# A vision block on one core: bursts spread over the first pass, projection one pair later, routing in the other pairs, fp16 halves for q, k and v

## The chip, the cores and the metric

The kernel runs on one core of one Trainium2 chip. The metric is the device time of one execution in microseconds, lower is better. TensorE (PE) multiplies, VectorE (DVE) and ScalarE (ACT) do elementwise work, GpSimd (POOL) does small work and indirect transfers, SyncE (SP) issues most of the other transfers.

## The reference

The program computes one block over 8 sequences of 512 tokens and a class token (4104 rows of 256 values).

```python
h = einsum('bhid,oi,od->bho', x, weighted_sum, weight)         # token mixing
h = concatenate([cls_tok, h], axis=1)
n = layernorm(h)
q, k, v = split(n @ w_qkv.T + b_qkv)                            # 16 heads of 16
p = softmax(einsum('bnhd,bngd->bnhg', q, k) * C**-0.5)          # heads attend to heads of the same token
h = h + reshape(einsum('bnhg,bngd->bnhd', p, v)) @ w_out.T + b_out
n = layernorm(h)
router = softmax(n @ W_router); the 2 best of 8 experts, renormalised
h = h + sum_e weight_e * ((silu(n @ W_gate_e + b) * (n @ W_up_e + b)) @ W_out_e + b)
```

Attention is over the 16 heads of one token, so each token is independent there. All values are fp32 in the reference.

## The kernel before

The program has three stages: `attend_stage` (the first pass: tokens, attention, output projection, routing), `expert_stage` (40 steps of 256 gathered rows) and `combine_stage`. The change touches the first alone.

The first pass takes 33 tiles of 128 rows, grouped by twos into **pairs**: pair 0 is the class tile alone, pair g is tiles 2g-2 and 2g-1, up to pair 16. A loop `for i in range(-1, LAST + 2)` (LAST is 17) is written out once for each engine, and the order of calls in it is the order in that engine's queue. Each engine works its queue strictly in order and waits on semaphores. In iteration i:

- the bursts (8 of 4 blocks each, `bursts_of(i)`) of pair i run: `logits` (PE) writes two bursts to the two L banks, `largest` (DVE) takes their maxima, `turn_max` (PE) transposes these once all eight are there, `split_max` (DVE) splits them, SP stores them (`store_max`), `keyed` (PE) makes the logits again with the maximum taken off, `exponent` (ACT) and `values` (PE) follow. `keyed(p + 1)` needs both banks, so it waits for both exponents of the step before it.
- pair i+1 is normalised already; `transpose_z1` (PE) and `copy_z1t` (ACT) turn it, `queries`, `keys` and `make_v` (PE) make q, k and v, `high` (ACT), `low` and `reorder` (DVE) and twelve SP transfers stage q and k.
- pair i+2 is begun: `tokens` (PE, 8 matmuls of fp32 for a tile), `copy_h` (ACT), `layer_stats` (DVE), `root` (POOL), `layer_norm` (DVE). I call its two tiles A and B.
- older tiles go through `transpose_att`, `project` and `residual` (output projection, two tiles of `att_tiles(i)`), then an iteration later through `second_norm`, `transpose_z2`, `route` on PE and `copy_rl` on DVE (router logits, `z2_tiles(i)`). `project` and `route` write the same bank as `keys` (KY_BANK), so each waits until the one before is read; `project` waits on `rl_read`, which `copy_rl` gives.
- in every second iteration a group of four tiles is routed: DVE `route`, `weights_of`, `slots_of`, PE `ranking` into Z1T_BANK, POOL `scatter` (8 indirect transfers). The next `transpose_z1` writes Z1T_BANK too, so it waits for `rank_read`, given by the second operation of `slots_of`.
- an expert's gate and up weights are split into fp16 halves on the way: even iterations `weight_size` (DVE) and `weight_max` (POOL), odd ones `weight_scale`, `split_high` (ACT) and `split_low` (DVE).

Of the kernel before, what the change touches and what calls it, by code (L numbers as in the profile page):

```python
# [17 lines left out]
P = 128  # L18
# [126 lines left out]
def att_tiles(i):  # L145

    j = i - 3
    return [] if j < 0 or i > LAST else [2 * j, 2 * j + 1] if i < LAST else list(range(2 * j, NT))


def z2_tiles(i):

    j = i - 4
    return [] if j < 0 else [2 * j, 2 * j + 1] if i <= LAST else list(range(2 * j, NT))
# [7 lines left out]
def routed_in(i):  # L162

    if i == LAST + 1:
        return [B - 1, B]
    return [(i - 5) // 2] if i >= 5 and i % 2 else []
# [47 lines left out]
def attend_stage(nc, banks, kept, x_t, cls, tok_w, tok_ws, w_qkv, b_qkv, w_o, b_o, w_router, w_gu, h, att_dram,  # L214
# [9 lines left out]
    with ExitStack() as ctx:  # L224
# [22 lines left out]
        wqk = sb("wqk", [P, KC, 2, 2, P])  # L247
        wv = sb("wv", [P, KC, C])
# [11 lines left out]
        mags = sb("mags", [P, 2, 3, 2])  # L260
        qk_scale = sb("qk_scale", [P, 4, 2])
# [6 lines left out]
        z1t = sb("z1t", [P, KC, 2 * P])  # L268
# [8 lines left out]
        vs = sb("vs", [P, 2, C])  # L277
        vb = sb("vb", [P, 2, VCOLS])
# [56 lines left out]
        stats_done, eps_added, rstd_done, z1_done = sem("stats_done"), sem("eps_added"), sem("rstd_done"), sem("z1_done")  # L335
        z1t_done, z1t_copied = sem("z1t_done"), sem("z1t_copied")
# [201 lines left out]
        def _(pool):  # L538
# [33 lines left out]
            pool.memset(half[:, :], -0.5).then_inc(filled, 1)  # L572
            pool.memset(qs1[:, :, :], 0.0).then_inc(staged, 1)
# [16 lines left out]
            pool.tensor_copy(id16[:, :], id32[:, :]).then_inc(cast, 1)  # L590
# [15 lines left out]
        def _(act):  # L606
# [12 lines left out]

            def copy_z1t(g, tau):  # L620
# [3 lines left out]
                src = Z1T_BANK[:, 0:KC * P].rearrange("p (c m) -> p c m", c=KC)  # L624
# [48 lines left out]
            act.wait_ge(masks_stored, 16 * 4)  # L673
            for i in range(-1, LAST + 2):
# [6 lines left out]
                if i >= 1 and i % 2 and (e := i // 2) < E:  # L681
                    split_high(e)
                if early:
                    high(i + 1, 0, QV_BANK, q_done, q_high, q_stacked)
                    high(i + 1, 1, KY_BANK, k_done, k_high, k_stacked)
                for n in z2s[0:TPB]:
                    row_high(n)
                for n in z2s[0:2]:
                    copy_z2t(n)
# [6 lines left out]
                for n in ahead[0:1] if i >= 0 else []:  # L696
                    copy_h(n)
                for g in routed_in(i):
                    router_exp(g)
# [918 lines left out]
```

## Time and profile before

| what | us |
|---|---|
| median of 3 runs | 1058.82 (1051.25 to 1059.13) |
| profiled execution | 1048.48 |
| its span, first to last instruction | 1046.2 |
| first pass, to the first transpose of the expert stage | 625.0 |
| iteration 8 (even), start of its queries to the next | 29.86 |
| iteration 9 (odd), the same | 33.25 |

The times are those of one core. The profiled execution's own time is 2.3 us over its span; the median lies 10.3 us above it.

### The profile page before, as it was taken

How to read it: one execution, taken by the hardware profiler on the slowest of the kernel's cores; microseconds unless marked ns; L12 is line 12 of the kernel's file. 1: busy time of each engine (PE TensorE's matmuls, PEld its weight loads, DVE VectorE, ACT ScalarE, POOL GpSimd, SP SyncE). 2: the span in 40 equal slices, each digit the busy share in tenths (PEclk: the TensorE clock that was granted, in tenths of full speed). 3: DMA queues.
4: the chain of work that ended last, by engine and by line, in shares of the span. 5: the costliest groups of instructions: out<-in, count | busy, mean ns of one | idle time of the engine just before them, and what ended most of it. 6: DMA issues, size and time to landing. Idle time of an engine off the chain costs nothing. (4 is left out here: it accounts for less than half of the span.)

```text
span 1046.2 us, 20839 instructions
## 1 busy us (share of the span) xinstructions
PE 877.0 (84%) x6430; PEld 721.7 (69%) x6431; DVE 533.5 (51%) x1285; ACT 365.6 (35%) x695; POOL 206.4 (20%) x303
## 2 busy tenths in 40 slices
PE   4779999998989989899767519999999999999910
PEld 3557777776777867677546308888888888888810
DVE  5476766776768677676643332223233323233326
ACT  1123333433343433433322214444444444444400
POOL 2010101130412214022030431122222112222110
PEclk9789999999999999999776658999999999999965
DMA  5546463453635447353442145632111111111039
GB/s 173 143 105 174 111 189 77 125 172 106 213 92 156 124 117 213 96 150 75 89 165 91 41 164 216 213 110 62 52 50 55 55 51 57 51 58 52 13 116 366
DMA packets 143542, 123.97 MB, mean 118 GB/s; under 512 B 82968, under 2 KB 118079, under 8 KB 140272
## 3 DMA queue, kind: packets, MB, share of 16 engines
q1 hardware_dynamic: 132256, 101.97, 33.9%
q0 software_dynamic: 6976, 16.89, 4.6%
q10 hardware_dynamic: 4240, 4.20, 1.1%
q8 instruction: 41, 0.67, 0.3%
q14 instruction: 29, 0.24, 0.1%
HBM read 68.72 MB, written 42.58 MB: 106 GB/s over the span
## 5 line engine op out<-in xcount | busy, mean ns | idle before, releaser
L1457 DVE SCALAR_TENSOR_TENSOR hid<-bank,bu,sg 128x256 f32<-128x256 f32 x160 | 77.4, 484 | 210.9 <-ACT sg L1415 210.9
L1479 PE MATMUL bank<-zt,gu 128*128 128x256 f16 x640 | 175.9, 275 | 1.3 <-ACT zt L1430 1.3
L1481 PE MATMUL bank<-zt,gu 128*128 128x256 f16 x640 | 175.8, 275 | 0.0
L1480 PE MATMUL bank<-zt,gu 128*128 128x256 f16 x640 | 175.8, 275 | 0.0
L1490 PE MATMUL bank<-down,hid 128*128 x640 | 159.9, 383 | 0.0
L1415 ACT ACTIVATE sg<-bank,bg,inv_scale 128x256 f32<-128x256 f32 x160 | 90.2, 563 | 179.8 <-PE bank L1481 150.7
L1394 POOL DMA_INDIRECT expert_out<-yw,zg x80 | 78.8, 985 | 303.9 <-ACT yw L1423 291.7
L806 PE MATMUL bank<-vb,gu 128*128 128x96 f32 x1026 | 137.6, 285 | 0.5 <-ACT gu L644 0.5
L841 PE MATMUL bank<-gu 128*128 128x256 f32 x512 | 126.2, 387 | 12.7 <-DVE gu L1187 11.7
L806 PEld LDWEIGHTS bank<-vb,gu 128*128 128x128 f32 x1026 | 129.3, 199 | 6.9 <-issue 1.5
L1490 PEld LDWEIGHTS bank<-down,hid 128*128 128x128 f32 x640 | 112.2, 190 | 11.4
L841 PEld LDWEIGHTS bank<-gu 128*128 128x128 f32 x512 | 93.8, 192 | 25.8 <-DVE gu L1187 11.4
L1035 DVE TENSOR_REDUCE nmx<-bank 128x4 f32<-128x512 f32 (+1 forms) x129 | 82.6, 682 | 29.4 <-PE bank L762 29.0
L644 ACT ACTIVATE gu<-bank,att_scale 128x512 f32<-128x512 f32 (+1 forms) x129 | 81.3, 681 | 42.8 <-PE bank L762 42.8
L762 PE MATMUL bank<-gu 56*128 56x128 f16 (+1 forms) x1026 | 53.5, 225 | 39.2 <-DVE nmx L1035 22.9
L762 PEld LDWEIGHTS bank<-gu 56*128 56x128 f16 (+1 forms) x1026 | 30.3, 97 | 75.3 <-DVE nmx L1035 28.5
L1480 PEld LDWEIGHTS bank<-zt,gu 128*128 x640 | 63.1, 99 | 15.3
L563 POOL DMA_INDIRECT routed<-zx,slot x66 | 65.3, 989 | 31.0 <-issue 22.3
L1479 PEld LDWEIGHTS bank<-zt,gu 128*128 x640 | 63.1, 99 | 11.9 <-issue 3.1
L1481 PEld LDWEIGHTS bank<-zt,gu 128*128 x640 | 63.1, 99 | 7.7
L1154 DVE COPY gu<-zg 128x2048 f16<-128x2048 f16 x34 | 67.2, 2020 | 0.0
L1447 DVE SCALAR_TENSOR_TENSOR ye<-bank,inv_scale,bd 128x256 f32<-128x256 f32 x80 | 35.0, 480 | 62.2 <-PE bank L1490 62.2
(161 smaller groups left out, 1006.3 us busy)
## 6 DMA issues: line engine op xcount, KB each, us to landing
gu<-in_x_t SPq DMA_DIRECT2D x32, 512.0 KB, 6.5
zg<-hl SPq DMA_DIRECT2D x204, 64.0 KB
zg<-routed SPq DMA_DIRECT2D x40, 258.0 KB, 2.7
down<-in_w_gu SPq DMA_DIRECT2D x8, 1024.0 KB, 7.3
gu_halves<-gu SPq DMA_DIRECT2D x8, 1024.0 KB, 5.1
gu<-gu_halves SPq DMA_DIRECT2D x8, 1024.0 KB, 5.6
eo<-expert_out SPq DMA_DIRECT2D x8, 1024.0 KB, 13.9
v_dram<-vs SPq DMA_DIRECT2D x34, 128.0 KB, 3.2
```

The costliest lines, as they stand in the source:

```text
L644: act.activation(prob[:, x % PR, :, :].rearrange("p j m -> p (j m)")[:, 0:cols], L_BANK[x % 2][:, 0:cols], ACT.Exp, scale=att_scale[:, :]) ...
L762: last[tau] = pe.matmul(L_BANK[(x + tau) % 2][:, j * P:(j + 1) * P], left[r, s, k, :], right[r, s, k, :], start=True, stop=True)
L806: last = pe.matmul(dst, prob[:, x % PR, j, :], pair, start=True, stop=True)
L841: last = pe.matmul(H_BANK[:, 0:C], xs[:, n % XR, c * P:(c + 1) * P], wtok[:, c, :], start=c == 0, stop=c == XC - 1)
L1035: dve.tensor_reduce(nmx[:, at_:at_ + blocks], L_BANK[x % 2][:, 0:blocks * P].rearrange("p (j m) -> p j m", j=blocks), AX.X, ALU.max, negat ...
L1394: pool.indirect_dma_start(out=expert_out[:, :], out_offset=bass.IndirectOffsetOnAxis(ap=zg[:, s, t, ROW - 1:ROW].bitcast(U32), axis=0), in ...
L1415: act.activation(sg[:, c, :], GU_BANK[c][:, 0:TR], ACT.Silu, scale=inv_scale[:, bass.ds(e, 1)], bias=bg[:, bass.ds(e * MC + c, 1)]).then_i ...
L1457: dve.scalar_tensor_tensor(hid[:, s % 2, c, :], GU_BANK[c][:, TR:2 * TR], bu[:, bass.ds(e * MC + c, 1)], sg[:, c, :], ALU.add, ALU.mult).t ...
L1479: pe.matmul(dst, hi, z_hi, start=k == 0, stop=False)
L1480: pe.matmul(dst, hi, z_lo, start=False, stop=False)
L1481: last = pe.matmul(dst, lo, z_hi, start=False, stop=k == KC - 1)
L1490: last = pe.matmul(Y_BANK[t][:, 0:C], hid[:, s % 2, c, t * P:(t + 1) * P], down[:, bass.ds(e * (MC * C) + c * C, C)], start=c == 0, stop=c ...
```

## The change

**Orders.** `att_tiles(i)` begins at i = 4 where it began at 3, takes four tiles in iteration 16 and the last five in 17; `z2_tiles(i)` is `att_tiles(i - 1)` and so has four tiles in 17. Routing moves from the odd iterations 5 to 17 to the even ones 6 to 16, and 17. On PE a pair's four `logits` are spread over the first part of the iteration among `keys`, `tokens` of A, `make_v` and `tokens` of B; the first output projection stands between `turn_max` and `keyed`; both `make_v` stand ahead of `keyed`. On DVE the two `residual` calls are taken apart, and `weight_size` and the parts of routing are placed among the `reorder`s. On ACT `split_high` goes behind the four `high`s, and `router_exp` behind the second exponent.

**Halves.** z1 is split into two fp16 halves: `z1_halves` (ACT, high) and `z1_rest` (DVE, low). `transpose_z1` turns four fp16 blocks for a tile where it turned two of fp32, and `copy_z1t` copies 512 fp16 values a partition where it copied 256 of fp32. The q, k and v weights are scaled and split at the start; each fp32 matmul of q, k and v becomes three fp16 ones (high by high, high by low, low by high).

```diff
 def att_tiles(i):
-    j = i - 3
-    return [] if j < 0 or i > LAST else [2 * j, 2 * j + 1] if i < LAST else list(range(2 * j, NT))
+    j = i - 4
+    if j < 0 or i > LAST:
+        return []
+    return list(range(2 * j, 2 * j + (4 if i == LAST - 1 else 2))) if i < LAST else list(range(2 * j + 2, NT))
 def z2_tiles(i):
+    return att_tiles(i - 1)
 def routed_in(i):
+    if i >= LAST:
+        return [B - 2] if i == LAST else [B - 1, B]
+    return [(i - 6) // 2] if i >= 6 and i % 2 == 0 else []
...
# scalar, queue of an iteration
+            def z1_halves(n):
+                u = nth(n)
+                act.wait_ge(z1_done, u + 1)
+                wait(act, z1t_done, u - 1)
+                act.activation(z1h[:, u % 2, 0:C], z1[:, u % 2, :], ACT.Copy).then_inc(z1_high, 1)
-                if i >= 1 and i % 2 and (e := i // 2) < E:
-                    split_high(e)
+                if i == -1:
+                    for n in pair_of(1):
+                        z1_halves(n)
                 if early:
                     high(i + 1, 0, QV_BANK, q_done, q_high, q_stacked)
                     high(i + 1, 1, KY_BANK, k_done, k_high, k_stacked)
+                if i >= 1 and i % 2 and (e := i // 2) < E:
+                    split_high(e)
...
# tensor
                 for k in range(KC):
-                    last = pe.matmul(QV_BANK[:, c * 2 * P:(c + 1) * 2 * P], wqk[:, k, 0, c, :], z1t[:, k, :], start=k == 0, stop=k == KC - 1)
+                    dst = QV_BANK[:, c * 2 * P:(c + 1) * 2 * P]
+                    pe.matmul(dst, wqk[:, k, 0, 0, c, :], z1t[:, k, :], start=k == 0, stop=False)
+                    pe.matmul(dst, wqk[:, k, 0, 0, c, :], z1t[:, KC + k, :], start=False, stop=False)
+                    last = pe.matmul(dst, wqk[:, k, 0, 1, c, :], z1t[:, k, :], start=False, stop=k == KC - 1)
...
                 for c in range(2):
                     if early:
                         keys(i + 1, c, y_before, rl_before)
+                for n in ahead[0:1]:
+                    tokens(n, 0, 2)
+                logits_of(1)
+                for n in ahead[0:1]:
+                    tokens(n, 2, XC)
                 logits_of(2)
...
+                if early:
+                    make_v(i + 1, 0)
+                for n in z2s[0:1] if i < LAST else []:
+                    transpose_z2(n)
+                for n in ahead[1:2]:
+                    tokens(n, 0, 2)
+                logits_of(3)
+                for n in z2s[1:2] if i < LAST else []:
+                    transpose_z2(n)
+                for n in ahead[1:2]:
+                    tokens(n, 2, 5)
                 if todo:
                     turn_max(i)
+                for n in atts[0:1] if full else []:
+                    transpose_att(n)
+                for n in ahead[1:2]:
+                    tokens(n, 5, XC)
+                if i < LAST and z2s:
                     route(z2s, y_before, k_now)
...
                 else:
-                    keyed(i, 0)
+                    for n in atts[0:1]:
+                        project(n, k_now, rl_now)
+                    for n in atts[1:2]:
+                        transpose_att(n)
                     if early:
                         make_v(i + 1, 1)
+                    keyed(i, 0)
                     for p in range(NB // 2):
                         if p + 1 < NB // 2:
                             keyed(i, p + 1)
-                        if p == 1:
+                        if p == 2:
                             for g in routed_in(i):
-                                ranking(g)
+                                ranking(g, i)
                         values(i, 2 * p, todo[2 * p])
+                        for n in atts[p + 1:p + 2]:
+                            project(n, k_now, rl_now)
                         values(i, 2 * p + 1, todo[2 * p + 1])
+                        for n in atts[p + 2:p + 3]:
+                            transpose_att(n)
...
# vector, queue of a full iteration behind copy_rl
+                    for n in atts[0:1]:
+                        residual(n)
                 for n in ahead[1:2]:
                     layer_stats(n)
                     layer_norm(n)
                 if early:
                     copy_v(i + 1, 1)
+                if i >= 1 and i % 2 and (e := i // 2) < E:
+                    split_low(e)
+                if full:
+                    for g in routed_in(i):
+                        route(g)
+                    for n in atts[1:2]:
+                        residual(n)
+                if i >= 0 and i % 2 == 0 and (e := i // 2) < E:
+                    weight_size(e)
...
                     reorder(i + 1, qs1, q_stacked, qst, q_ordered)
+                if full:
+                    for g in routed_in(i):
+                        weights_of(g)
+                    for n in ahead[0:1]:
+                        z1_rest(n)
                 if early:
                     reorder(i + 1, ks1, k_stacked, kst, k_ordered)
                 if full:
-                    for n in atts:
+                    for n in atts[2:]:
                         residual(n)
+                    for n in ahead[1:2]:
+                        z1_rest(n)
                     for g in routed_in(i):
                         slots_of(g)
```

## Rows read from the trace of the kernel before

**Rows 1.** Stretches: us; busy us of PE, PEld, DVE, ACT, POOL; clock; DMA.
```profile
274.97:304.83 29.86, 28.62 (x216) 23.16 (x216) 20.84 (x41) 11.33 (x24) 9.33 (x13) 1.00 0.46 131
304.83:338.08 33.25, 29.33 (x223) 23.56 (x223) 25.13 (x76) 13.34 (x26) 5.34 (x13) 1.00 0.56 151
176.96:495.96 319.00, 289.91 (x2191) 233.62 (x2191) 229.92 (x576) 123.50 (x250) 73.50 (x125) 1.00 0.50 138
90.70:116.51 25.81, 24.44 (x189) 19.67 (x190) 20.10 (x40) 8.21 (x16) 1.96 (x5) 1.00 0.46 131
```
**Rows 2.** Waits of PE from 177 to 500: us, times, longest.
```profile
PE bank L762 <- DVE nmx L1035: 12.5, 10, 1.5
```
**Rows 3.** Timeline of PE in iteration 8: start, duration, group, idle before it.
```profile
274.97 1.99 PE L814 MATMUL bank<-z1t,wqk 128*128 128x256 f32 x8
...
283.27 0.27 PE L780 MATMUL bank<-id,nmx 128*32 128x128 f32 x1 [0.24 <-DVE nmx L1035]
...
287.09 1.05 PE L866 MATMUL bank<-wr,z2t 128*128 128x128 f32 x8
...
289.81 0.40 PE L762 MATMUL bank<-gu 58*128 58x128 f16 x8
...
291.56 0.40 PE L762 MATMUL bank<-gu 58*128 58x128 f16 x8 [0.29 <-ACT gu L644]
...
297.74 0.28 PE L851 MATMUL bank<-bo_parts,ones 3*128 3x256 bf16 x1
...
303.94 0.41 PE L749 MATMUL bank<-id,z 128*128 128x128 f32 x2 [0.56 <-ACT z1t L627]
```
**Rows 4.** Timeline of PE in the expert stage: fp16 matmuls of 256 columns.
```profile
706.10 0.27 PE L1479 MATMUL bank<-zt,gu 128*128 128x256 f16 x1
...
707.41 0.27 PE L1479 MATMUL bank<-zt,gu 128*128 128x256 f16 x1
```
**Rows 5.** Timeline of ACT at the end of iteration 8.
```profile
300.48 1.14 ACT L657 ACTIVATE zx<-zx 128x512 f16<-128x512 f16 x2
...
303.42 0.38 ACT L627 ACTIVATE z1t<-bank 128x256 f32<-128x256 f32 x1 [1.80 <-PE bank L749]
```
**Rows 6.** Timeline of DVE in iteration 8.
```profile
287.09 0.76 DVE L1091 SCALAR_TENSOR_TENSOR zx<-z,zx 128x256 f16<-128x256 f32 x2
...
292.10 0.41 DVE L1021 TENSOR_SCALAR z<-h,mv,rstd 128x256 f32<-128x256 f32 x1 [1.00 <-POOL rstd L546]
...
299.12 0.42 DVE L1072 TENSOR_TENSOR h<-bank,h 128x256 f32<-128x256 f32 x1 [2.40 <-PE bank L853]
```
**Rows 7.** Timeline of DVE in iteration 9: route, split_low, weights_of, slots_of.
```profile
320.45 0.37 DVE L1103 MAX8 top<-rl 128x8 f32<-128x8 f32 x4
...
322.21 2.34 DVE L1172 SCALAR_TENSOR_TENSOR gu<-down,gmax,gu 128x2048 f16<-128x2048 f32 x1
324.48 0.18 DVE L1125 TENSOR_REDUCE total<-ex 128x4 f32<-128x32 f32 x1
...
335.97 0.17 DVE L1143 TENSOR_TENSOR count<-bank,count 128x8 f32<-128x8 f32 x1
```
**Rows 8.** Timeline of PE in iteration 1.
```profile
72.90 0.27 PE L780 MATMUL bank<-id,nmx 128*32 128x128 f32 x1 [0.41 <-DVE nmx L1035]
...
78.57 0.40 PE L762 MATMUL bank<-gu 58*128 58x128 f16 x8 [0.22 <-DMA gu<-mxs]
```
**Rows 9.** Timeline of POOL at the end of iteration 8.
```profile
305.31 0.25 POOL L552 TENSOR_SCALAR rstd<-mv 128x1 f32<-128x1 f32 x1 [7.03 <-issue]
```
**Rows 10.** Timeline of DVE at the start of the pass.
```profile
30.47 0.41 DVE L1021 TENSOR_SCALAR z<-h,mv,rstd 128x256 f32<-128x256 f32 x1 [1.00 <-POOL rstd L546]
```
**Rows 11.** Timeline of PE in iteration 17.
```profile
564.35 1.56 PE L866 MATMUL bank<-wr,z2t 128*128 128x128 f32 x8 [0.56 <-ACT z2t L612]
```
**Rows 12.** Stretches of iteration 15, as in Rows 1.
```profile
500.66:503.50 2.84, 0.40 (x8) 0.22 (x8) 1.29 (x3) 2.84 (x7) 0.00 (x0) 1.00 0.00 1
503.50:510.30 6.80, 5.11 (x25) 4.08 (x25) 4.50 (x11) 0.78 (x3) 0.00 (x0) 0.50 0.41 97
```

More of the change, by code:

```diff
@@ L162, in routed_in, with units_until @@
 def routed_in(i):
-    if i == LAST + 1:
-        return [B - 1, B]
-    return [(i - 5) // 2] if i >= 5 and i % 2 else []
+    if i >= LAST:
+        return [B - 2] if i == LAST else [B - 1, B]
+    return [(i - 6) // 2] if i >= 6 and i % 2 == 0 else []
+def units_until(i):
+    return sum(len(units_of(z2_tiles(q))) for q in range(i))
 def group_of(g):
@@ L745, in transpose_z1 @@
                 u = nth(n)
-                pe.wait_ge(z1_done, u + 1)
+                pe.wait_ge(z1_low, u + 1)
                 wait(pe, z1t_copied, u)
-                for c in range(KC):
-                    last = pe.transpose(Z1T_BANK[:, c * P:(c + 1) * P], z1[:, u % 2, c * P:(c + 1) * P], id32[:, :])
+                for c in range(2 * KC):
+                    last = pe.transpose(Z1T_BANK[:, 0:KC * P].bitcast(F16)[:, c * P:(c + 1) * P], z1h[:, u % 2, c * P:(c + 1) * P], id16[:, :])
                 last.then_inc(z1t_done, 1)
@@ L1212, in _ @@
             layer_norm(CLS)
+            z1_rest(CLS)
+            for k in range(KC):
+                chain.link(dve.tensor_scalar(worder.rearrange("p (g d) -> p g d", g=NH), raw[:, k, 2 * C:].rearrange("p (d g) -> p g d", g=NH),
+                                             up[:, 2:3], None, ALU.mult))
+                chain.link(dve.tensor_copy(wv[:, k, 0, :], worder))
+                last = dve.tensor_tensor(wv[:, k, 1, :], worder, wv[:, k, 0, :], ALU.subtract)
+                chain.link(last) if k == 0 else last.then_inc(v_ready, 1)
             for n in pair_of(1):
@@ L1256, in _ @@
                     row_low(n)
-                for g in routed_in(i):
-                    route(g)
-                    if i > LAST:
+                full = len(todo) == NB
+                if not full:
+                    for g in routed_in(i):
+                        route(g)
                         weights_of(g)
                         slots_of(g)
-                if i >= 0 and i % 2 == 0 and (e := i // 2) < E:
-                    weight_size(e)
-                if i >= 1 and i % 2 and (e := i // 2) < E:
-                    split_low(e)
-                for g in routed_in(i) if i <= LAST else []:
-                    weights_of(g)
+                else:
+                    for n in atts[0:1]:
+                        residual(n)
                 for n in ahead[1:2]:
```

150 lines of the change are left out of this document (75 added, 75 removed).

## The prediction

> **What bounds the kernel now.** I read the page first: PE is busy in nine tenths of almost every slice of the first pass, at the full clock. Then the stretches by iteration. An even iteration takes 29.86 us, an odd one 33.25, both at the full 2.4 GHz, and PE's busy time differs by only 0.7 us between them [rows 1]: PE carries both, and the odd ones add idle time. Ten iterations, 5 to 14, take 319.0 us; less five even ones of 29.86, the odd ones average 33.9. The waits of PE show where: 12.5 us of waits of `logits` for `largest`, 2.5 for each odd iteration [rows 2]; ACT runs `split_high` ahead of `high`, and DVE's `low` ahead of the next `largest` waits for it. Last the timelines, engine by engine, since a queue in order can wait where busy shares show nothing. Behind the pass comes a latency-bound tail, then the expert stage, which the diff leaves alone.
>
> **The change, step by step.** The span is 1046.2 us, 2.3 us of the profiled 1048.5 lie around it. Below, zero is the start of `turn_max`.
>
> *Halves.* A group of eight fp32 passes of 256 columns takes 1.99 us with the last one's end [rows 3], some 0.22 a pass. Twelve fp16 matmuls of 256 columns start over 1.31 us, 706.10 to 707.41 [rows 4]. q, k and v of a pair: 24 passes, 5.2 us, become 36, 3.9: **-1.3 us** for a pair on PE (to -1.8 if the handover between groups is counted in). The transposes stay as they are (four blocks of one pass for two of two). But `copy_z1t` now copies 512 values: two such copies take 1.14 us, 0.6 each, against 0.38 for 256 [rows 5]. Both copies lie between PE and its next work (0.56 us idle for one [rows 3]), so **+0.5 us** a pair (0 to 0.6). The Trainium skill (ScalarE: Activation LUTs, What ACT_TABLE_LOAD costs) says an ACTIVATE costs a fixed part and 0.833 ns an element, for fp32 and bf16 alike. By bytes the copies would stay at 0.38 us and this term would be nothing; Rows 5 agree with the page.
>
> *`project` moved ahead of `keyed`.* DVE is busy from `turn_max` until `row_low` ends at 287.85, 4.6 us after 283.27 [rows 3, 6]: `split_max`, `low`, the statistics of A, `copy_v`, 0.7 us of waiting for POOL, the norm, `row_low`. `copy_rl` is behind all that, and `project` waits for it: PE may start it at 4.7. PE arrives after `turn_max` 0.1, a transpose 0.25, six passes of tokens 1.3 and `route` 0.9 (287.09 to the next group) [rows 3], at 2.6. So a **new wait of 2.1 us** in every iteration from 5 on. Before, `project` stood seven microseconds behind `route` and this was hidden.
>
> *`make_v` moved ahead of `keyed`.* From `keyed(0)` to `keyed(1)` are 1.75 us [rows 3]: two exponents. `make_v` filled 1.1 of it. With nothing there, **+1.1 us idle** a pair.
>
> *`max_stored`.* In iteration 1 `keyed` got its DMA 5.67 us after `turn_max`, with a wait of 0.22 [rows 8]. From iteration 5 on PE arrives at 6.85 and pays nothing (the 2.1 us above cover it). In iterations 1 to 3 there is no projection and PE arrives at 2.2: a wait of 3.1 (2.8 to 3.5), where tokens stood before.
>
> *An iteration now.* From queries to `turn_max`, PE in order: q, k 2.6; tokens 16 + 10 passes 5.6; three logits groups 1.0; `make_v` 0.65; two transposes 0.5; handovers 0.6: 11.0 us, no wait left for `largest` (each pair of maxima takes 1.3 us and has over 2). Behind it: `project` from 4.7, a transpose, `make_v`, `keyed(0)` 6.85, `keyed(1)` 8.6, and the rest of before, from 291.56 to the first of the two transposes 0.94 ahead of 303.94 [rows 3], 11.4, less one projection 1.2 and two transposes 0.5: the next `transpose_z1` at 18.35. Two transposes and copies to the queries: 1.83 before, 2.4 now. **Odd: 11.0 + 18.35 + 2.4 = 31.8 us**, against 33.9.
>
> *Even iterations now carry routing.* DVE follows `project`: y is read 1.4 us after it starts (297.74 to 299.12 [rows 3, 6]), 6.1; `residual` 1.1, 7.2; statistics of B 0.6, the wait for POOL 1.0 [rows 6], norm and `copy_v` 0.75, 9.6; route 320.45 to 322.21, 1.8 [rows 7], 11.4; second `residual` 12.5; `weight_size` 2.2, 14.7; `reorder` 2.0, 16.7; `weights_of`, eight small operations from 324.48, 1.3 [rows 7]; `z1_rest` 0.35 (as `row_low` [rows 6]), 18.3; `reorder` 2.0, `z1_rest` 0.35, 20.6; two operations of `slots_of` (to 335.97 + 0.17 [rows 7]) 0.4: `rank_read` at 21.0, transposes at 21.1. PE was ready at 18.8, `ranking` 0.45 included. **Even: 11.0 + 21.1 + 2.4 = 34.5 us**, against 29.9. In odd iterations `split_low` (2.3) is the only long one in this chain, and it ends by 17.5, unseen.
>
> POOL: `weight_max` now comes behind a later `weight_size`, 14.7; after it POOL needed 7.03 us until its next `root2` [rows 9], so both are ready by 24.0 and `second_norm` comes at 24.1. I cost it at nothing, with 0.1 us of cover; 0 to 1 us. The scatters move to the odd iterations' start and end ahead of `root` there. The Trainium skill (GPSIMD Engine Reference, Instruction dispatch) puts the first call of freshly loaded code at some 6 us. With 6 in place of 7.03 the cover would be 1.1 us and the sum the same. SP's transfers keep their order and fit.
>
> *Start.* Until now `high` of pair 0 came at once. Now ACT takes the two `z1_halves` of pair 1 first, which need the norm at 30.47 + 0.41 [rows 10]; the twelve transfers of q and k, serial on SP, start later by some 6 us, of which their old wait for `low` absorbs half: **+3** (2 to 5).
>
> *Tail.* Iteration 17 turns and routes four tiles where it did two: one more `route` of 1.56 us [rows 11] and its copies, **+2.5** (0 to 4). Iterations 15 and 16: the stalls for `largest` go, routing moves to 16 where DVE is idle: **-4** (-7 to -1).
>
> **Sum**, clock as before: five even (6 to 14) 5 x 4.6 = +23; five odd (5 to 13) 5 x -2.1 = -10.5; iterations 1 and 2, 28.5 against 25.8 [rows 1], +5.5; 3 and 4, which lose a projection and get the new waits, -2.5; start +3, tail +2.5, 15 and 16 -4. Together **+17 us**.
>
> **The clock.** Behind 2.84 us with 0.4 of work (and a wait to 504.3), PE's clock fell from 2.4 to 1.2 GHz for 6.8 us [rows 12]; with the odd iterations' waits as they are it stayed up [rows 1]. Two places now look like the first: after an even iteration 2.3 us idle, a transpose, 0.9 idle, a transpose and one group, 0.6 idle; and in iterations 1 to 3 3.1 idle, 0.3 work, 1.4 idle. A half-rate stretch of 6.8 us does 3.4 us of work less; part of it falls on idle time, so I take half, 1.7, for each (0 to 3.4). Eight places: **+13**. Sum +30.
>
> **The rivals.**
> - *The clock stays up.* The nearest rows are one stall longer than these. Then +17: 1076 us in the measure of the median.
> - *VectorE keeps up.* This one is faster. If `rl_read` came by 2.6 instead of 4.7 and `slots_of` by 18.8 instead of 21.0, PE would be the bound in all iterations: odd 29.7, even 30.2. That takes 10 x 2.1 and 5 x 2.3 off the 17, and with the clock up gives -15: 1043. It decides at 2.6 us from `turn_max` to the read. Against it: 4.6 us of DVE's queue is measured; for it: 0.7 of this is a wait, and A's tokens now end well before.
> - *The clock falls at `project` too*, 2.1 us idle in eleven iterations at about 1.7 more: +19, 1107.
> - *Half of the new waits.* If the read takes half as long and one of the three late DVE steps hides, the sum is near nothing: 1059. That the halves don't cut PE's work would be 17 x 1.3 = 22 us worse, but Rows 4 leave little room.
>
> **How the numbers follow.** Chances: forecast 0.40, clock up 0.25, VectorE keeps up 0.14, clock at `project` 0.11, half 0.10. The likeliest is +30 on the median of 1058.8: 1088 us. The range, 1050 to 1112, takes in all but the VectorE case and the worst of the last. Under 1% is about what a measurement of this kernel can't tell from no change. Faster comes from the VectorE case, 0.14; the same from the half case and the low end of clock up, 0.13; slower the rest, 0.73.
>
> **What would show it.** Even iterations near 34.5 us and odd ones near 31.8 from queries to queries; in them `project` waiting about 2 us for `rl` (L1096 of before), `keyed` 1.4 for the exponents; `transpose_z1` waiting for `count` some 2 us behind even iterations; no wait of `logits` for `nmx`; granted clock below 1.0 behind even iterations. It is wrong if even iterations stay near 30: then a DVE step that I took as queued ahead is not, or `project` didn't wait.

## The result and the profile after

The changed kernel takes 1105.2 us, the median of four runs (1102.9 to 1107.0), against 1055.0 (1049.5 to 1059.1) for the kernel before beside it: a ratio of 1.0466, 95% interval 1.0416 to 1.0515. It is slower, as forecast, and by more: +50 us on the medians where +30 was forecast. The 1105 us lie inside the range of 1050 to 1112. The profiled span grew by 56.3 us, from 1046.2 to 1102.5, and the mean granted clock went from 0.922 to 0.877.

First the line of the page with the clock granted to PE, in 40 equal slices of the span (9 is 90% or more of full speed), before and after.

```profile
PEclk9789999999999999999776658999999999999965
```
```profile
PEclk9877688899899998989966755999999999999965
```

Before, the digit is 9 from the fourth slice to the nineteenth, where iteration 14 ends. Now ten of the first twenty slices are below 9. The end of the pass was low before too. Then the stretches, with the columns of [rows 1]: iterations 1 to 4 together, iteration 2, iterations 5 (odd), 7 (odd) and 8 (even), and 5 to 14 together.

```profile
71.27:212.30 141.03, 120.83 (x835) 100.14 (x835) 79.39 (x153) 41.81 (x76) 9.95 (x18) 0.79 0.39 108
106.20:144.01 37.81, 30.81 (x205) 25.61 (x206) 21.25 (x42) 9.31 (x18) 2.99 (x5) 0.73 0.17 37
212.30:243.45 31.15, 27.14 (x231) 22.22 (x231) 22.45 (x49) 14.51 (x27) 8.10 (x12) 1.00 0.64 173
277.83:313.99 36.16, 32.13 (x231) 25.40 (x232) 22.71 (x49) 14.39 (x27) 16.10 (x20) 0.86 0.69 209
313.99:347.77 33.78, 28.08 (x240) 22.83 (x240) 24.55 (x72) 12.62 (x27) 3.63 (x5) 0.98 0.21 44
212.30:552.88 340.58, 293.79 (x2351) 236.98 (x2351) 236.28 (x596) 135.14 (x270) 90.70 (x117) 0.94 0.45 126
```

And iterations 1 to 4 of the kernel before:

```profile
62.79:176.96 114.17, 106.87 (x799) 85.48 (x797) 79.07 (x156) 40.46 (x76) 9.17 (x23) 0.98 0.49 133
```

The 56.3 us lie so. Up to the queries of iteration 1: 71.3 against 62.8, +8.5. Iterations 1 to 4: 141.0 against 114.2, +26.9. Iterations 5 to 14: 340.6 against 319.0 [rows 1], +21.6. All behind: 549.6 against 550.2, -0.6. On PE, iterations 5 and 7 run the same matmuls with the same waits (iteration 7 has eight scatters on POOL besides); one has the clock at 1.00 and takes 31.15 us, the other 0.86 and 36.16. So I estimate that of the 21.6 us in iterations 5 to 14 a quarter is length at full clock and the rest the clock: 5 x 31.15 + 5 x 33.78 is 324.7, 5.7 above before, and 15.9 us are left.

The clock stood at 0.50, which is 1.2 GHz, in one stretch inside each of iterations 1 to 4 (10.2 to 20.5 us long), and in an earlier one that ended at 73.2. In iterations 5 to 14 it did so in twelve stretches of 3.4 us and from 551.1 on. Five of these thirteen begin within 1.8 us of the end of an even iteration (278.0, 346.3, 414.5, 486.2, 551.1). The other eight lie inside an iteration; in those PE was busy from end to end. The first of the five:

```profile
278.00:281.40 3.40, 3.40 (x18) 2.43 (x17) 1.99 (x7) 0.84 (x2) 2.18 (x5) 0.50 0.76 186
```

The waits of PE in iterations 5 to 14 (us, times, longest), which answer to [rows 2]. The wait of the logits (L795 here) for `largest` is gone. The waits for `rl` and, ahead of the queries, for `z1t` (L848) are new. Three grew: the exponents' `gu` from 2.9 us in all to 13.6, `z1t` ahead of the second transposes from 5.7 to 7.8, `count` from 3.1 to 7.0.

```profile
PE bank L893 <- DVE rl L1141: 14.0, 10, 1.5
PE bank L795 <- ACT gu L661: 13.6, 10, 1.4
PE bank L782 <- ACT z1t L644: 7.8, 10, 0.8
PE bank L782 <- DVE count L1188: 7.0, 5, 1.9
PE bank L848 <- ACT z1t L644: 3.4, 10, 0.4
```

The timeline of PE in iteration 8, as [rows 3] (start, duration, group, idle before it), shows them in their places: `turn_max` at 324.77, `route`, a wait for `copy_rl` ahead of `project`, `make_v`, `keyed(0)`, a wait for the exponents, and at the end a wait for `slots_of` ahead of `transpose_z1`.

```profile
324.77 0.27 PE L813 MATMUL bank<-id,nmx 128*32 128x128 f32 x1
...
326.71 1.13 PE L908 MATMUL bank<-wr,z2t 128*128 128x128 f32 x8
329.23 0.28 PE L893 MATMUL bank<-bo_parts,ones 3*128 3x256 bf16 x1 [1.39 <-DVE rl L1141]
...
331.37 0.40 PE L795 MATMUL bank<-gu 58*128 58x128 f16 x8
333.13 0.40 PE L795 MATMUL bank<-gu 58*128 58x128 f16 x8 [1.35 <-ACT gu L661]
...
345.32 0.40 PE L782 MATMUL bank<-id,z1h 128*128 128x128 f16 x4 [1.89 <-DVE count L1188]
346.49 0.58 PE L782 MATMUL bank<-id,z1h 128*128 128x128 f16 x4 [0.78 <-ACT z1t L644]
```

In iteration 2 there is one that the prediction did not have. PE's timeline there:

```profile
116.73 0.27 PE L813 MATMUL bank<-id,nmx 128*32 128x128 f32 x1
116.84 1.46 PE L883 MATMUL bank<-gu 128*128 128x256 f32 x6
122.81 0.37 PE L871 MATMUL bank<-wv,z1t 128*128 128x256 f16 x1 [4.51 <-DVE vs L1094]
...
126.14 0.61 PE L795 MATMUL bank<-gu 58*128 58x128 f16 x8 [1.35 <-ACT gu L661]
```

The second `make_v` needs `copy_v` of the first, and that stands on DVE behind 3.1 us of work that splits the output bias (L117 to L122), once, in this iteration:

```profile
118.49 0.27 DVE L117 CAST bo_parts<-bo 3x256 bf16<-3x256 f32 x1
...
120.63 0.98 DVE L122 SCALAR_TENSOR_TENSOR bo_parts<-bo_parts,id 3x256 bf16<-3x256 bf16 x2
...
122.20 0.47 DVE L1094 SCALAR_TENSOR_TENSOR vs<-bank,inv_v,bv 128x256 f32<-128x256 f32 x1
```

At the start DVE waits for the maximum over the partitions (timeline of DVE), which came at 13.07 us on POOL before and comes at 19.49 now:

```profile
19.94 0.16 DVE L1242 TENSOR_TENSOR qk_scale<-mags 128x3 f32<-128x3 f32 x1 [4.54 <-POOL mags L590]
```

### The profile page after: what moved, and what is told of

Same layout as the page of the kernel before. It is cut to its first block and busy times, and to the rows that moved or that the text cites. A ratio compares the mean times of both kernels' runs of the same rounds, so it can differ in the third digit from the quotient of the medians.

```text
span 1102.5 us, 21488 instructions
## 1 busy us (share of the span) xinstructions
PE 897.7 (81%) x6700; PEld 739.7 (67%) x6701; DVE 554.9 (50%) x1333; ACT 384.9 (35%) x728; POOL 242.6 (22%) x303
## 5 line engine op out<-in xcount | busy, mean ns | idle before, releaser
L839 PE MATMUL bank<-vb,gu 128*128 128x96 f32 x1026 | 155.5, 315 | 0.5 <-ACT gu L661 0.5
L839 PEld LDWEIGHTS bank<-vb,gu 128*128 128x128 f32 x1026 | 148.1, 228 | 7.8 <-issue 2.7
L883 PE MATMUL bank<-gu 128*128 128x256 f32 x512 | 127.5, 389 | 13.9 <-DVE gu L1232 13.4
L1080 DVE TENSOR_REDUCE nmx<-bank 128x4 f32<-128x512 f32 (+1 forms) x129 | 82.8, 684 | 71.3 <-PE bank L795 67.9
L795 PE MATMUL bank<-gu 56*128 56x128 f16 (+1 forms) x1026 | 55.6, 232 | 38.8 <-ACT gu L661 21.7
L795 PEld LDWEIGHTS bank<-gu 56*128 56x128 f16 (+1 forms) x1026 | 31.5, 99 | 68.4 <-ACT gu L661 24.7
L554 POOL TENSOR_SCALAR rstd<-mv 128x1 f32<-128x1 f32 x33 | 8.1, 244 | 293.1 <-DVE mv L1054 292.8
```

Source lines behind the costliest of these rows:

```text
L795: last[tau] = pe.matmul(L_BANK[(x + tau) % 2][:, j * P:(j + 1) * P], left[r, s, k, :], right[r, s, k, :], start=True, stop=True)
L839: last = pe.matmul(dst, prob[:, x % PR, j, :], pair, start=True, stop=True)
L883: last = pe.matmul(H_BANK[:, 0:C], xs[:, n % XR, c * P:(c + 1) * P], wtok[:, c, :], start=c == 0, stop=c == XC - 1)
L1080: dve.tensor_reduce(nmx[:, at_:at_ + blocks], L_BANK[x % 2][:, 0:blocks * P].rearrange("p (j m) -> p j m", j=blocks), AX.X, ALU.max, negat ...
```

## The experiments

Kernels a part at a time, in three groups that each shared a chip and their runs of the kernel before (medians 1053.8, 1055.8 and 1057.5 us). Ratios are to the kernel before; stretches have the columns of [rows 1]. "Iterations 1 to 4" and "5 to 14" go from queries to queries. "Under the change" is a difference of two medians. The kernel before took 1055.0 us beside the change and up to 2.5 us more beside the others, so a difference under some 3 us tells nothing there.

**Halves alone.** The kernel before with the diff's `z1_halves`, `z1_rest`, fp16 weights and copies put in, and the fp16 identity cast early:

```diff
+                    for n in ahead[0:1] if i >= 0 else []:
+                        z1_halves(n)
...
-                    last = pe.matmul(QV_BANK[...], wqk[:, k, 0, c, :], z1t[:, k, :], ...)
+                    dst = QV_BANK[:, c * 2 * P:(c + 1) * 2 * P]
+                    pe.matmul(dst, wqk[:, k, 0, 0, c, :], z1t[:, k, :], ...)
+                    pe.matmul(dst, wqk[:, k, 0, 0, c, :], z1t[:, KC + k, :], ...)
+                    last = pe.matmul(dst, wqk[:, k, 0, 1, c, :], z1t[:, k, :], ...)
```

> The orders of the kernel before on all engines, with q, k and v from fp16 halves (and the identity's fp16 copy early on GpSimd, as in the change). Theory (the orders cost, the halves pay): queries of pair 0 start 6 to 9 us later than the 22.7 of before, because the chain that splits the weights on VectorE is longer and the maximum over the partitions comes later; then each iteration from 0 to 15 is 0.8 to 1.3 us shorter by TensorE's fp16 products; the clock stays full from the third iteration on as before; whole -2 to -12 us against before. Rival (the halves make the early loss of the change): iterations 1 to 4, with one more ScalarE copy and one more VectorE subtraction per tile, are longer than before by 3 to 7 us each, so the whole is +10 to +30 us and the clock falls there.

Measured: 1060.8 us, 1.0064 (1.0022 to 1.0106): +7.0 us where -2 to -12 was expected, a miss. Queries of pair 0 at 31.65 us, 9.0 late. Iterations 1 to 4, iterations 5 to 14, and one even iteration:

```profile
71.49:190.82 119.33, 107.12 (x860) 86.39 (x861) 82.24 (x164) 44.71 (x84) 8.79 (x22) 0.93 0.46 127
190.82:510.90 320.08, 282.24 (x2350) 226.75 (x2351) 236.73 (x596) 134.37 (x270) 73.50 (x125) 0.98 0.49 138
418.18:447.48 29.30, 27.33 (x232) 22.17 (x232) 21.41 (x43) 12.38 (x26) 8.97 (x13) 1.00 0.45 132
```

The start costs the upper end of what was expected, and an even iteration at full clock is shorter by 0.56 us (29.86 before), less than the 0.8 to 1.3 expected. In this execution the pass keeps nothing of it, since the clock fell in iteration 3 (36.6 us against 30.5 before) and a few later ones. The rival's +3 to 7 us in each of iterations 1 to 4 did not come: iteration 3 alone is longer, by 6.1 us, and the four together by 5.2. The profiled execution took 1069.9 us, and half of the ten took 1054.8 to 1057.9; whether the clock fell so in those isn't shown.

**Orders alone.** The changed kernel with q, k and v in fp32 again, and so with the start of the kernel before (queries of pair 0 at 22.85 us).

> The change's orders on all engines (bursts spread, projection one pair later, routing in even pairs) with q, k and v in fp32 from fp32 weights as before. Theory (the orders cost): queries of pair 0 at 22.7 us as before, iterations 1 to 4 together 20 to 27 us longer than before, the even iterations from 6 on about 35 us and the odd ones about 32.5, the clock falling in the iterations as it does in the change; whole +45 to +65 us against before. Rival (the early loss is of the halves): iterations 1 to 4 within 5 us of before, whole +25 to +35 us.

Measured: 1102.4 us, 1.0466 (1.0427 to 1.0505). Iterations 1 to 4, 5 to 14, and 4, 11 and 12 alone:

```profile
65.25:207.92 142.67, 123.61 (x773) 101.53 (x771) 75.71 (x145) 37.70 (x68) 11.09 (x18) 0.82 0.38 104
207.92:550.16 342.24, 302.02 (x2190) 243.77 (x2190) 228.06 (x576) 125.07 (x250) 92.22 (x117) 0.96 0.46 126
178.16:207.92 29.76, 27.25 (x204) 21.86 (x204) 18.97 (x36) 9.05 (x18) 5.11 (x5) 1.00 0.24 46
413.97:446.17 32.20, 28.60 (x216) 23.20 (x216) 21.55 (x47) 13.42 (x25) 16.44 (x20) 1.00 0.72 201
446.17:480.12 33.95, 29.30 (x223) 23.68 (x223) 23.80 (x69) 11.59 (x25) 3.62 (x5) 0.99 0.30 76
```

The orders carry the whole loss: the same ratio as the change, +28.5 us in iterations 1 to 4 and +23.2 in 5 to 14. What the halves cost at the start they give back later. Here iteration 4 kept its clock and took 29.76 us. Under these orders the halves take 1.05 us from an odd iteration (32.20 to 31.15) and 0.2 from an even one, where DVE is what PE waits for.

**The copy of the expert's weights last, on the kernel before.**

```diff
                 for k in range(len(early)):
                     copy_z1t(i + 1, k)
-                if i >= 1 and i % 2 and (e := i // 2) < E:
-                    split_high(e)
                 if early:
                     high(i + 1, 0, QV_BANK, q_done, q_high, q_stacked)
                     high(i + 1, 1, KY_BANK, k_done, k_high, k_stacked)
+                if i >= 1 and i % 2 and (e := i // 2) < E:
+                    split_high(e)
```

> The kernel before with one edit: ScalarE's copy of an expert's weights in the odd iterations stands behind the four copies of the queries' and keys' halves, not ahead of them. Theory: the odd iterations of before (33.3 to 34) lose the 2.45 us that this copy holds the queries' copy back, as the prediction priced it; 31.4 us each, and the whole is -10 to -17 us (7 iterations). Rival: the copy of the weights is then late for VectorE's half (split_low) or the keys' copies were not what TensorE waits for: odd iterations unchanged within 0.5 us, whole within 4 us.

Measured: 1036.1 us, 0.9819 (0.9784 to 0.9853). Iteration 9, then 5 to 14:

```profile
299.40:331.28 31.88, 29.27 (x223) 23.57 (x223) 25.03 (x76) 13.47 (x26) 5.35 (x13) 1.00 0.61 157
175.79:484.68 308.89, 289.45 (x2190) 233.66 (x2190) 229.14 (x576) 124.09 (x250) 73.50 (x125) 1.00 0.54 143
```

Odd iterations go from 33.9 on average to 31.9, -10.1 us over ten iterations. Iteration 3 gives 1.7 more and the part behind iteration 14 1.9; the profiled spans differ by 13.2 us, the medians by 17.7. This is a part of the change (it moves `split_high` so too), and the part that pays. What stays of the wait for `largest` is 4.0 us in the ten, of 12.5 [rows 2].

**The fp16 identity late, on the change.** On GpSimd, the wait for the constants and the copy go from the head of the queue to behind the maximum over the partitions.

```diff
             pool.memset(half[:, :], -0.5).then_inc(filled, 1)
-            pool.wait_ge(consts, 16)
-            pool.tensor_copy(id16[:, :], id32[:, :]).then_inc(cast, 1)
...
                 pool.partition_all_reduce(mags..., P, ...max).then_inc(mags_all, 1)
+            pool.wait_ge(consts, 16)
+            pool.tensor_copy(id16[:, :], id32[:, :]).then_inc(cast, 1)
```

> The changed kernel with one edit: GpSimd's fp16 copy of the identity, which waits for the constants, stands behind the maximum over the partitions of the weights' magnitudes and not at the head of GpSimd's queue. Theory: the maximum is taken 5 to 6 us earlier, VectorE's 4.5 us of waiting for it goes, and the queries of pair 0 start at 26 instead of 31.6 us; what is late then is VectorE's chain of weight splitting; whole -4 to -6 us against the change. Rival: the start hangs on VectorE's chain or on tile 1 of the tokens anyhow, and the queries start less than 2 us earlier.

Measured: 1103.2 us, 1.0446 (1.0416 to 1.0475). DVE waits 0.33 us for the maximum where it waited 4.54, and the queries of pair 0 start at 26.26, 5.4 earlier. But iteration 5 starts at 208.7 (212.3 in the change) and iteration 15 at 551.4 (552.9): the clock fell more in between (0.77 against 0.79 in iterations 1 to 4, 0.93 against 0.94 in 5 to 14), and the end has 2 us or less of it, where 4 to 6 were expected.

**`make_v` of the second tile late, on the change.**

```diff
                         transpose_att(n)
-                    if early:
-                        make_v(i + 1, 1)
                     keyed(i, 0)
+                    if early:
+                        make_v(i + 1, 1)
```

> The changed kernel with one edit: on TensorE, the v product of the pair's second tile (make_v 1) stands behind the first keyed product and not ahead of it, as before. Theory (the orders open waits, and the waits let the clock fall): the 1.35 us between the first two keyed products goes down to about 0.2, the waits for copy_v in iterations 0 to 3 (1.2, and 4.5 in iteration 2) shrink by about 0.5 us each, and with fewer waits the clock falls less often: an undisturbed odd iteration of 31.2 becomes 30.0, iterations 1 to 4 together lose 5 us or more, whole -15 to -30 us against the change. Rival (the wait moves on: VectorE is the bound): the iterations keep their length within 0.4 us and the clock's falls stay; whole within 5 us of the change.

Measured: 1084.7 us, 1.0261 (1.0226 to 1.0296), 20.5 us under the change: -7.6 in iterations 1 to 4, -10.9 in 5 to 14, where the clock averages 0.96 and not 0.94. The waits of PE, iterations 1 to 4:

```profile
PE bank L795 <- DMA gu<-mxs: 11.0, 4, 3.7
...
PE bank L871 <- DVE vs L1094: 1.1, 1, 1.1
```

and 5 to 14:

```profile
PE bank L782 <- DVE count L1188: 11.6, 5, 2.3
...
PE bank L795 <- ACT gu L661: 5.6, 10, 0.6
```

The direction is the theory's, its mechanism half. The wait for the exponents fell from 1.35 to 0.6, but in even iterations the wait for `slots_of` grew by as much (1.4 to 2.3 each on average), and an odd one at nearly full clock still took 31.4 us. In iterations 1 to 3 the wait for `copy_v` went but for 1.1 us in iteration 2, and 3.0 to 3.7 us of waiting for the DMA of the maxima came in its place: PE had only stood at another door.

**Projection behind the second keyed product too.** Besides the edit above (ScalarE's `copy_attt` of the second tile goes behind the second exponent as well):

```diff
-                    for n in atts[0:1]:
-                        project(n, k_now, rl_now)
-                    for n in atts[1:2]:
-                        transpose_att(n)
                     keyed(i, 0)
...
                         if p + 1 < NB // 2:
                             keyed(i, p + 1)
+                        if p == 0:
+                            for n in atts[0:1]:
+                                project(n, k_now, rl_now)
+                            for n in atts[1:2]:
+                                transpose_att(n)
```

> As the run before, and besides: TensorE's output projection of the first tile and the transposes of the second stand behind the second keyed product, and ScalarE's copy of those transposes behind the second exponential, so nothing is projected ahead of the bursts. Theory: the 1.4 us in which TensorE waits for copy_rl in iterations 5 to 14 goes too, undisturbed odd iterations 29 us and even ones 32, whole -25 to -45 us against the change. Rival: VectorE's order still has the residual of the first tile ahead of the layer norm and of copy_v, so it now waits for the projection, the reordering of queries and keys comes later and the first logits of the next pair wait for it: iterations no shorter than the change's, or longer.

Measured: 1117.7 us, 1.0575 (1.054 to 1.061). Waits of PE in iterations 5 to 14:

```profile
PE bank L795 <- DMA gu<-mxs: 18.2, 10, 2.7
PE bank L782 <- DVE count L1189: 10.5, 5, 2.3
PE bank L795 <- ACT gu L661: 8.5, 8, 2.2
PE bank L782 <- DVE z1h L1067: 6.1, 4, 1.7
```

The theory falls and the rival holds. The 14.0 us for `copy_rl` are gone, but 18.2 for the DMA of the maxima are there, and DVE, whose queue still has `residual` first, delivers `z1_rest` late.

**Filler.** Matmuls that nobody reads, put into the waits of the change:

```diff
+            def filler(i, count):
+                pe.wait_ge(max_split, 2 * i + 2)
+                for _ in range(count):
+                    pe.matmul(Z1T_BANK[:, 2 * P:4 * P], id16[:, :], wqk[:, 0, 0, 0, :, :], ...)
...
+                    if i >= 5:
+                        filler(i, 12)
                     for n in atts[0:1]:
                         project(n, k_now, rl_now)
...
+                    if i <= 3:
+                        filler(i, 38 if i == 2 else 9)
                     if early:
                         make_v(i + 1, 1)
+                    if i == 0:
+                        filler(i, 60)
                     keyed(i, 0)
+                    filler(i, 10)
```

> The changed kernel with matmuls added whose results nobody reads (fp16, 128 x 256, 0.109 us each at full clock), placed where TensorE waits: 10 between the first two keyed products in every full iteration, 12 ahead of the first projection in iterations 5 and up, 9 ahead of make_v 1 in iterations 0 to 3 (38 in iteration 2), 60 ahead of the first keyed product in iteration 0. They are a little shorter than the waits they stand in, so no work starts earlier by them. Theory (most of the loss is the clock, which falls for the waits): the granted clock stays at 1.0 from iteration 2 on, iterations 1 to 4 fall from 34 to 38 us to 28 to 31, the others stand at 31.2 (odd) and 33.8 (even); whole -30 to -45 us against the change though more is computed. Rival (the clock falls for another reason, such as the load): the clock still falls and the whole is 0 to +10 us.

(Those for iteration 0 stand in a branch that iteration 0 does not take.) Measured: 1073.5 us, 1.0159 (1.0131 to 1.0188): 31.7 us under the change, though PE computes more. Iterations 1 to 4, and 5 to 14:

```profile
71.76:190.49 118.73, 108.10 (x933) 87.26 (x931) 78.93 (x153) 41.77 (x76) 9.75 (x18) 0.98 0.46 127
190.49:523.47 332.98, 308.13 (x2570) 248.69 (x2571) 235.89 (x596) 134.97 (x270) 90.56 (x117) 0.97 0.47 130
```

This shows where the early loss is: with the work order unchanged, 22.3 of the 26.9 us in iterations 1 to 4 come back with the clock, and 4.6 stay, what the new waits add less what the halves save. In 5 to 14 only 7.6 us come back. The clock still falls five times there, and the wait for `slots_of`, which had no filler, is still there with 9.4 us. The filler also costs length: iteration 5, at 1.00 in both, takes 33.08 us with it and 31.15 without. So in iterations 5 to 14 the run shows the clock's part in its direction, not its size. It does show where the falls come from: the five left (254.6, 322.9, 387.8, 456.0, 520.9) all stand within 3 us ahead of the end of an even iteration, at the wait that had no filler, and the eight inside iterations are gone.

**The parts that pay, together.** The kernel before with the halves, the late copy of the expert's weights and the late identity.

> The orders of the kernel before, with q, k and v from fp16 halves, the identity's fp16 copy behind the maximum over the partitions, and ScalarE's copy of the expert's weights behind the four highs (runs e1, e3 and e4 together). Theory (the three add up): even iterations 29.3, odd ones 31.4, start +3.7 us against before; e3's -18 us, the halves' -0.5 x 15 and +3.7: whole -18 to -24 us against before. Rival (the halves' longer first iterations keep the clock down as in e1, 36.6 us in iteration 3): whole -5 to -14 us.

Measured: 1035.7 us, 0.982 (0.9778 to 0.9862). Iterations 1 to 4, 5 to 14, then 8 and 9:

```profile
65.51:175.30 109.79, 100.48 (x860) 80.95 (x861) 81.77 (x164) 44.89 (x84) 8.79 (x22) 0.99 0.51 138
175.30:483.32 308.02, 276.94 (x2351) 224.24 (x2351) 236.15 (x596) 135.07 (x270) 73.54 (x125) 0.99 0.54 143
270.50:299.74 29.24, 27.27 (x232) 22.19 (x232) 21.41 (x43) 12.39 (x26) 8.98 (x13) 1.00 0.49 144
299.74:331.64 31.90, 27.81 (x239) 22.53 (x239) 25.84 (x78) 14.61 (x28) 5.70 (x13) 1.00 0.64 161
```

It beats both kernels, and it is no faster than the one edit alone. Even iterations gain 0.6 us; odd ones gain nothing: PE's 1.5 us less work turns into a wait for `largest` (8.3 us in the five). The start is still 3.2 us later than before, and in iteration 6 the clock fell (30.7 us). That the three gains don't add is a miss of the theory, though the whole is near what it gave.

**The old order of bursts in iterations 1 to 3, on the change.** TensorE alone; the other engines keep the new orders.

```diff
+                if 1 <= i <= 3:
+                    for c in range(2):
+                        if early:
+                            queries(i + 1, c)
+                    logits_of(1)
+                    for c in range(2):
+                        if early:
+                            keys(i + 1, c, y_before, rl_before)
+                    logits_of(2)
+                    for n in ahead[0:1]:
+                        tokens(n, 0, 4)
+                    logits_of(3)
...
+                    for n in ahead[0:1]:
+                        tokens(n, 4, 6)
...
+                    if todo:
+                        turn_max(i)
...
+                    for n in ahead[0:1] if i else []:
+                        tokens(n, 6, XC)
+                    if early:
...
+                        make_v(i + 1, 0)
+                    for n in ahead[1:2] if i else []:
+                        tokens(n, 0, 4)
+                    for n in ahead[1:2]:
+                        tokens(n, 4, XC)
...
+                    if i <= 3:
+                        keyed(i, 0)
                     if early:
                         make_v(i + 1, 1)
-                    keyed(i, 0)
+                    if i > 3:
+                        keyed(i, 0)
```

> The changed kernel with one edit: in iterations 1 to 3 TensorE issues bursts, tokens, v products and the turning of the maxima in the order of the kernel before (second burst between queries and keys, maxima turned before the last two token pieces and both v products, first keyed product ahead of make_v 1). Theory (TensorE's new order opens the waits that cost the early iterations their clock): iterations 1 to 3 take 28.3, 25.2 and about 29 us as with the halves in the old orders, clock 1.0 from iteration 2; iteration 4 is 30; whole -22 to -32 us against the change. Rival (VectorE's and ScalarE's new orders open them): iterations 1 to 3 lose less than 8 us together.

Measured: 1074.4 us, 1.0165 (1.0116 to 1.0214), 30.8 under the change. Iterations 1 to 4:

```profile
72.27:178.69 106.42, 95.98 (x834) 77.39 (x834) 78.44 (x153) 41.71 (x76) 10.60 (x18) 0.99 0.51 142
```

34.6 us less than in the change, and 7.8 less than before, whose iteration 3 has projections that come one iteration later here (25.3 us against 30.5; "about 29" had missed that). So the early loss was opened by TensorE's own order. In the change the maxima are turned when only six passes of tokens and one v product are left, too few to cover their way to `keyed`; the run puts back the bursts, the turning and the place of `keyed` together, so it doesn't part them. VectorE's and ScalarE's new orders cost these iterations nothing.

**Routing in the odd iterations, on the change.**

```diff
     if i >= LAST:
-        return [B - 2] if i == LAST else [B - 1, B]
-    return [(i - 6) // 2] if i >= 6 and i % 2 == 0 else []
+        return [B - 3, B - 2] if i == LAST else [B - 1, B]
+    return [(i - 7) // 2] if i >= 7 and i % 2 else []
```

> The changed kernel with one edit: the routing of a group's tiles stands in the odd iterations from 7 on, where VectorE and ScalarE also split an expert's weights, and not in the even ones (the last groups in iterations 17 and 18). Theory (the wait of TensorE for the ranks goes where the routing goes, as the prediction's step of 34.5 for even and 31.8 for odd iterations has it): undisturbed even iterations 31 to 32 us, odd ones 33.5 to 35, the sum of a pair of iterations within 1 us of the change's 64.9; whole -4 to +6 us against the change. Rival (VectorE can't take splitting and routing in one iteration under the new order): odd iterations over 36 us, whole +10 us or more.

Measured: 1119.1 us, 1.0569 (1.0518 to 1.062). Iterations 10 and 11, both at full clock, and 5 to 14:

```profile
382.94:414.10 31.16, 27.14 (x232) 22.24 (x232) 21.16 (x43) 12.48 (x26) 10.64 (x13) 1.00 0.33 83
414.10:449.02 34.92, 28.08 (x239) 22.62 (x240) 25.61 (x78) 14.49 (x28) 7.40 (x13) 1.00 0.63 176
211.25:551.99 340.74, 289.48 (x2343) 233.68 (x2343) 230.74 (x567) 134.75 (x269) 86.62 (x117) 0.95 0.46 126
```

Even iterations without routing take the odd ones' 31.16: the even ones' 33.8 is routing. Iterations 5 to 14 cost the same together. The 13.9 us more lie from iteration 15 on, 12.9 of them between the last `turn_max` and the expert stage. Iteration 17 has two groups to route there. Their scatters hold the buffer that `row_high` writes, ScalarE waits 18.4 us for them, and PE 13.0 for `copy_z2t` behind it (0.7 in the change). The expectation had missed that.

**Filler in the combined kernel's two early waits.** 22 matmuls ahead of the first `make_v` and 66 ahead of the keyed product of iteration 0.

> The combined kernel (orders of before, halves, identity's copy late on GpSimd, weights' copy late on ScalarE) with matmuls added whose results nobody reads, in TensorE's two longest early waits: 22 ahead of the first v product at the start (a wait of 2.9 us) and 66 ahead of the keyed product of iteration 0 (a wait of 8.0 us). Theory (the clock falls at 33.5 and 57.4 us for these waits): the clock stays at 1.0 from about 30 us on, the stretch from 26 us to the queries of iteration 1 shrinks from 39.7 to about 35, whole -4 to -7 us against the combined kernel's 1.8% under before, so about 2.3% under. Rival: the added matmuls hold up the work behind them or the clock falls later in their place: within 2 us of the combined kernel.

Measured: 1037.3 us, 0.9811 (0.9773 to 0.9849), no different from the combined kernel. The clock in iteration 0 rose from 0.76 to 0.96 as the theory had it, and the iteration went from 26.5 to 26.25 us. From 26 us to the queries of iteration 1 it took 38.6 us, against 39.7 without the filler and 35 in the theory.

```profile
38.58:64.83 26.25, 20.95 (x155) 17.15 (x156) 16.24 (x25) 4.73 (x11) 2.80 (x5) 0.96 0.67 153
```

PE still waits 3.4 us there for the DMA of the maxima behind the filler. The rival holds: an iteration whose end is set by a transfer gains nothing from a faster clock.

## Why the prediction was right in direction and short in size

*Halves (-1.3 + 0.5 = -0.8 a pair).* Right: -1.05 in an odd iteration of the change, -0.6 in an even one of the old orders. `copy_z1t` takes 0.60 us now for 512 fp16 elements, 0.22 more than for 256 of fp32. PE idles 0.78 for the first copy where it idled 0.56, and 0.36 for the second ahead of the queries, where it didn't wait. The Trainium skill (ScalarE: Activation LUTs, What ACT_TABLE_LOAD costs) has an ACTIVATE pay by the element, fp32 and bf16 alike. The 0.22 us for 256 more elements agree, here for fp16. Where DVE or a transfer sets the end, the gain is nothing, and I had booked it everywhere.

*`project` ahead of `keyed` (new wait of 2.1).* Right in place, 1.4 to 1.5 in size, ten times: PE came 0.5 later than I had it, DVE read 0.3 earlier.

*`make_v` ahead of `keyed` (+1.1 idle).* Right: 1.35 against 0.29 before [rows 3].

*Odd 31.8, even 34.5.* 31.15 and 33.78 at nearly full clock; `turn_max` 10.8 behind the queries where 11.0 was forecast; `count` held the transposes for 1.9 us where 2.3 was forecast. The five pairs add 5.7 us to before, where +12.5 was in the sum.

*`max_stored` (3.1 in iterations 1 to 3).* The price was right and shows as 3.0 to 3.7 once `make_v` is out of the way. In the change itself the wait for `copy_v`, which I had not priced, came ahead of it: 1.2, 4.5 and 1.2. Of the wait for the maxima 1.0, 0 and 1.7 us were left. Length without the clock: +4.6 us in iterations 1 to 4, where +3 was forecast.

*Start (+3).* Wrong: +9.0 at the first queries, +8.5 at iteration 1. The step read was ScalarE's `z1_halves`. The one that cost most was a line that I gave no price at all: the cast of the identity with its wait for the constants at the head of GpSimd's queue. It put 5.4 us on the first queries. The other 3.6 (3.2 in the combined kernel) are put down to VectorE's chain that splits the weights, which no run takes out. The term that was read adds no length: from the first queries to those of iteration 1 it is 39.6 us, against 40.1 before.

*Tail (+2.5) and iterations 15 and 16 (-4).* -1.5 forecast. From iteration 15 to the expert stage it is 129.2 us against 129.1, so +0.1: -2.4 up to the last `turn_max`, +2.4 behind it. The rest of the -0.6, -0.7, lies in the expert stage, which the diff leaves alone. GpSimd's `weight_max`, at nothing: no wait of VectorE for it shows in iterations 5 to 14.

*The clock (eight places, +13).* This is the step that failed, in size. The filler gives 22.3 us for iterations 1 to 4 and the clean iterations 15.9 for 5 to 14, an estimate: 38, three times the 13. I counted one fall of 6.8 us at each of three early places and half its work as lost, 5 us in all. In iterations 1 to 4 the level was low in four stretches of 10.2 to 20.5 us. The five places behind even iterations were right: a fall stands at each. They lasted 3.4 us, the last one 6.8. But eight more falls lie inside the iterations, since I held the waits at `project` and at `keyed(1)` not to matter by themselves. The rival that has the clock fall at `project` too (1107) is nearest to what was measured, by luck. It has 7 us of clock in iterations 1 to 4 and some 25 in the rest, and 22 and 16 were found; of the first four only iteration 4 has a projection. What stays open: which of the waits with filler, at `project` or at `keyed(1)`, pulls the clock down inside an iteration. Iterations with the same waits stood at 1.00 and at 0.86, so a count of waits does not tell how often it falls.

The sum without these falls was +17 and came out at 8.5 + 4.6 + 5.7 - 0.6 = +18. That it agrees is luck: the start has 5.5 us more and iterations 5 to 14 have 6.8 less.

## What to carry to other kernels

Before spreading work evenly over a queue in order, list for each long round trip (maxima to memory and back, a read that frees a bank) what stands behind its start: whatever is moved ahead of it no longer covers it. Price a few microseconds of new waiting on the matrix engine by the half-rate stretch that may follow, not by its length; filler matmuls in the waits showed here, for iterations 1 to 4, which of the two the loss was. And read the diff for what it puts at the head of a queue, also of an engine that is idle four fifths of the time; the best version here is a single moved copy on ScalarE, 1.8% under the kernel before.

## What was not expected of the hardware

Some 317 more matmuls in iterations 1 to 14 (3503 in the trace against 3186) made the pass faster: the clock stood higher. Iterations of one execution with the same matmuls stood at a granted clock of 1.00, 0.95 and 0.86 with waits that agree within 0.1 us (iterations 5, 13 and 7 of the change), and in one kernel an iteration with 5.5 us idle stayed at 1.00 (iteration 5 of the run with the old bursts early). The same fp16 matmul of 256 columns starts every 0.11 us at 2.4 GHz and every 0.21 at 1.2, as in iteration 2 of the change, where the first v product's start at 113.36, 113.47 and 113.58 and the second's, behind the 4.5 us wait, at 122.97, 123.19 and 123.40.
